# x loaded, measured and normalised inside the first attention stage, on one Trainium2 core

### What is the reference?

```python
x = x + attn_a(_layernorm(x), Wq, Wk, Wq2, Wk2, Wv, Wproj)
x = x + ffn(_layernorm(x), ...)        # 8 experts, balanced assignment
x = x + attn_b(_layernorm(x), ...)
x = x + ffn(_layernorm(x), ...)

def _layernorm(x, eps=1e-5):
    m, v = mean(x, -1), var(x, -1)
    return (x - m) / sqrt(v + eps)

def attn_a(x, Wq, Wk, Wq2, Wk2, Wv, Wproj):      # 16 heads of 8, T = 256
    q, k, q2, k2, v = (heads(x @ W.T) for W in (Wq, Wk, Wq2, Wk2, Wv))
    q, k, q2, k2 = rotary(q), rotary(k), rotary(q2), rotary(k2)
    pattern = (q . k / 8) * (q2 . k2 / 8), 0 above the diagonal   # no softmax
    return (pattern @ v) @ Wproj.T
```

### What does the change do?

The first two phases are gone as phases. Their work is done inside attention_a. Six tiles of x are loaded first, then the identity, the projection weights, the rotation table, twelve more tiles, the output weights and the masks, then the other 46 tiles in two loads, and the constants of later phases last. TensorE and ScalarE wait for separate semaphores: the identity, the five projection weights, and the nine remaining pieces. The statistics are computed in three parts (6, 12 and 46 tiles): the first before the prologue, the second within it, and the third in turns 1 to 5, where VectorE takes bn_stats of 10, 10, 10, 10 and 6 tiles between its third and fourth pair of products, and ends with the scale and shift in turn 6.

```diff
@@ -125,8 +125,6 @@
         ffn_rows = nc.dram_tensor("ffn_rows", (TOKENS, D), F32, kind="Internal").ap()
-        phase(nc, load_x, d, k)
-        phase(nc, statistics, k, "a")
         phase(nc, attention_a, d, k)
...
@@ -137,53 +135,6 @@
-def load_x(nc, sem, d, k):
-
-    loads = 4
...
 def statistics(nc, sem, k, tag, twice=False):
...
@@ -254,6 +205,9 @@
     ROOMS = 3
+    PIECES = [slice(0, 6), slice(6, 18), slice(18, 40), slice(40, TILES)]
+    PARTS_X = [slice(0, 6), slice(6, 18), slice(18, TILES)]
+    LATER = range(1, 6)
...
+        moment, gap, gap2, var, std, msum = (sb(name, [P, TILES]) for name in ("moment", "gap", "gap2", "var", "std", "msum"))
+        eps = sb("eps", [P, 1])
...
         with nc.Block() as block:
             @block.sync
             def _(sp):
+                x_dram = d["L0_attn_a_x"].rearrange("b (t p) d -> p (b t) d", p=P)
+
+                def load_x(q):
+                    sp.dma_start(k["x"][:, PIECES[q], :], x_dram[:, PIECES[q], :]).then_inc(x_loaded[q], 16)
+
+                load_x(0)
+                sp.dma_start(k["ident"][:], d["c_ident"]).then_inc(ident_loaded, 16)
                 for s in range(4):
                     side, kind = s // 2, s % 2
-                    sp.dma_start(w_qk[:, side, :, kind, :], d["w_qk"][:, s, :].rearrange("p (q e) -> p q e", q=QUADS)).then_inc(weights, 16)
-                sp.dma_start(w_v[:], d["w_v_t"]).then_inc(weights, 16)
-                sp.dma_start(w_proj[:], d["w_proj_t"]).then_inc(weights, 16)
+                    sp.dma_start(w_qk[:, side, :, kind, :], d["w_qk"][:, s, :].rearrange("p (q e) -> p q e", q=QUADS)).then_inc(qk_loaded, 16)
+                sp.dma_start(w_v[:], d["w_v_t"]).then_inc(qk_loaded, 16)
                 low, high = slice(0, Q), slice(Q, P)
                 sp.dma_start(rope[:, 0], d["c_rope"][:, 0]).then_inc(weights, 16)
                 sp.dma_start(rope[low, 1], d["c_rope"][high, 1]).then_inc(weights, 16)
                 sp.dma_start(rope[high, 1], d["c_rope"][low, 1]).then_inc(weights, 16)
+                load_x(1)
+                sp.dma_start(w_proj[:], d["w_proj_t"]).then_inc(weights, 16)
                 sp.dma_start(causal[:, 0, :], d["c_causal"][:, high]).then_inc(weights, 16)
                 sp.dma_start(causal[low, 1, :], d["c_causal"][low, low]).then_inc(weights, 16)
                 sp.dma_start(causal[high, 1, :], d["c_causal"][low, high]).then_inc(weights, 16)
                 sp.dma_start(causal[low, 2, :], d["c_causal"][low, low]).then_inc(weights, 16)
                 sp.dma_start(causal[high, 2, :], d["c_causal"][high, high]).then_inc(weights, 16)
+                load_x(2)
+                load_x(3)
+                sp.dma_start(k["gain"][:], d["L0_ffn_ln_g"].rearrange("(d a) -> d a", a=1)).then_inc(k["norm_consts"], 16)
+                sp.dma_start(k["bias"][:], d["L0_ffn_ln_b"].rearrange("(d a) -> d a", a=1)).then_inc(k["norm_consts"], 16)
+                sp.wait_ge(cent_cleared, 1)
+                sp.dma_start(k["cent"][:, 0:E], d["centroids_t"]).then_inc(k["norm_consts"], 16)
+                for name in ("digits", "weight", "before", "lanes", "place", "eighth"):
+                    sp.dma_start(k[name][:], d["c_" + name]).then_inc(k["consts"], 16)
+
+                def wide(name, n):
+                    return d[name].rearrange("(a b) -> a b", a=1).broadcast_to([P, n])
+
+                w_all, b_all = k["w_all"], k["b_all"]
...
+                    sp.dma_start(dst, src).then_inc(k["b_consts"], 16)
 
             @block.gpsimd
             def _(pool):
                 pool.memset(blank[:], 0.0).then_inc(blank_done, 1)
                 for t in (*v, *own_v):
                     pool.memset(t[:], 0.0).then_inc(cleared, 1)
-                pool.wait_ge(weights, 16 * 14)
...
@@ -447,7 +443,14 @@
-                act.wait_ge(own_done, 1)
+                def deviate(n):
+                    part = PARTS_X[n]
+                    act.wait_ge(var_done, n + 1)
+                    act.activation(std[:, part], var[:, part], ACT.Sqrt, bias=eps[:], scale=1.0 / D).then_inc(std_done, 1)
+
+                act.wait_ge(stat_step, 1)
+                deviate(0)
+                act.wait_ge(ready, 1)
                 normalise(0)
                 copy_xt(0)
                 normalise(1)
@@ -455,8 +458,10 @@
                 copy_v(0, 0)
                 copy_keys(0, 0)
                 copy_xt(1)
+                act.wait_ge(own_done, 1)
                 spread_queries(0, 0, range(4))
                 normalise(2)
+                deviate(1)
 
                 def turn(g, par, more):
                     copy_first(g, 0)
@@ -476,16 +481,53 @@
                         spread_queries(g + 1, 1 - par, (2, 3))
                     copy_first(g, 4)
                     if more >= 3:
+                        act.wait_ge(ready, 1 + (g + 3 >= PARTS_X[1].start // PER) + (g + 3 >= PARTS_X[2].start // PER))
                         normalise(g + 3)
+                    if g == LATER.stop - 1:
+                        deviate(2)
 
                 plan(turn)
                 copy_z(B - 1)
 
             @block.vector
             def _(dve):
+                link = Chain(dve, stat_step)
+                dve.memset(k["cent"][:], 0.0).then_inc(cent_cleared, 1)
+                link(dve.memset(eps[:], EPS))
+
+                def first_measure(part):
+                    for n in range(part.start, part.stop):
+                        dve.bn_stats(k["halves"][:, n, :], k["x"][:, n, :]).then_inc(x_measured, 1)
+
+                def vary(n):
+                    part = PARTS_X[n]
+                    halves = k["halves"][:, part, :]
+                    dve.wait_ge(x_measured, part.stop)
+                    dve.tensor_tensor(moment[:, part], halves[:, :, 2], halves[:, :, 5], ALU.add).then_inc(stat_step, 1)
+                    dve.tensor_tensor(gap[:, part], halves[:, :, 1], halves[:, :, 4], ALU.subtract).then_inc(stat_step, 1)
+                    dve.tensor_tensor(msum[:, part], halves[:, :, 1], halves[:, :, 4], ALU.add).then_inc(stat_step, 1)
+                    dve.wait_ge(stat_step, 6 * n + 3)
+                    dve.tensor_tensor(gap2[:, part], gap[:, part], gap[:, part], ALU.mult).then_inc(stat_step, 1)
+                    dve.wait_ge(stat_step, 6 * n + 5)
+                    dve.scalar_tensor_tensor(var[:, part], gap2[:, part], D / 4.0, moment[:, part], ALU.mult, ALU.add).then_inc(var_done, 1)
+
+                def scale(n):
+                    part = PARTS_X[n]
+                    dve.wait_ge(std_done, n + 1)
+                    dve.reciprocal(k["rstd"][:, part], std[:, part]).then_inc(stat_step, 1)
+                    dve.wait_ge(stat_step, 6 * n + 6)
+                    dve.scalar_tensor_tensor(k["shift"][:, part], msum[:, part], -0.5, k["rstd"][:, part], ALU.mult, ALU.mult).then_inc(stat_step, 1)
+                    dve.wait_ge(stat_step, 6 * n + 7)
+                    dve.sem_inc(ready, 1)
+
+                dve.wait_ge(x_loaded[0], 16)
+                first_measure(PIECES[0])
+                vary(0)
+                dve.wait_ge(ident_loaded, 16)
                 dve.tensor_reduce(own[:], k["ident"][:].rearrange("p (r j e) -> p j r e", r=4, j=4), AX.XY, ALU.add).then_inc(own_done, 1)
                 dve.tensor_reduce(sides[:], k["ident"][:].rearrange("p (t e) -> p t e", t=PER), AX.X, ALU.add).then_inc(own_done, 1)
-                dve.wait_ge(weights, 16 * 14)
+                scale(0)
+                dve.wait_ge(weights, 16 * 9)
 
                 def rotate(g, t):
                     dve.wait_ge(proj_done, PER * g + t + 1)
@@ -524,10 +566,25 @@
 
                 rotate(0, 0)
                 rotate(0, 1)
+                dve.wait_ge(x_loaded[1], 16)
+                first_measure(PIECES[1])
+                vary(1)
                 rotate(1, 0)
+                scale(1)
+
+                def later_measure(g):
+                    first, step = PARTS_X[2].start, -(-(TILES - PARTS_X[2].start) // len(LATER))
+                    part = slice(first + step * (g - LATER.start), min(first + step * (g - LATER.start + 1), TILES))
+                    if part.start <= PIECES[2].start:
+                        dve.wait_ge(x_loaded[2], 16)
+                    if part.start <= PIECES[3].start < part.stop:
+                        dve.wait_ge(x_loaded[3], 16)
+                    first_measure(part)
 
                 def turn(g, par, more):
                     product(g, 0)
+                    if g == LATER.stop:
+                        scale(2)
                     if g > 1:
                         add_x(g - 2)
                     if more:
@@ -536,6 +593,10 @@
                     if g > 1:
                         measure(g - 2)
                     product(g, 2)
+                    if g in LATER:
+                        later_measure(g)
+                        if g == LATER.stop - 1:
+                            vary(2)
                     product(g, 3)
```

(27 more changed lines are left out.)

### What did one profiled run look like?

The page is one execution under the profiler, slowest core; times in us unless marked ns, Lnnn a source line. Parts: engine busy times, 40 slices in busy tenths (PEclk is TensorE's granted clock), DMA queues, the critical chain, the costliest instruction groups (busy, mean ns, idle before and its releaser), DMA issues. The chain is left out here.

```text
span 1336.5 us, 36666 instructions
## 1 busy us (share of the span) xinstructions
PE 1045.8 (78%) x14370; PEld 725.1 (54%) x14370; DVE 843.7 (63%) x2718; ACT 665.9 (50%) x1388; POOL 741.4 (55%) x683
## 2 busy tenths in 40 slices
PE   0499999999999976359999960739995547999993
PEld 0155556565656543136777750728884214777772
DVE  4267777777777657788886105675665788888400
ACT  0277777777777745603323320846774732223340
POOL 0288888888888850026777781003441004777886
PEclk9999999999999988559999985878997757999997
DMA  6000000000000004502333335000001621334333
GB/s 179 16 3 3 3 3 3 3 3 3 3 3 3 3 3 129 160 16 49 58 60 62 76 36 134 0 0 1 1 2 41 180 69 28 54 57 74 60 61 30
DMA packets 82886, 56.01 MB, mean 42 GB/s; under 512 B 13472, under 2 KB 74144, under 8 KB 82720
## 3 DMA queue, kind: packets, MB, share of 16 engines
q1 hardware_dynamic: 60192, 36.92, 9.9%
q0 software_dynamic: 22528, 16.79, 9.4%
HBM read 28.53 MB, written 25.17 MB: 40 GB/s over the span
## 5 line engine op out<-in xcount | busy, mean ns | idle before, releaser
L510 DVE TENSOR_TENSOR patt_aa<-p_second_aa,first_aa 128x512 f32<-128x512 f32 x320 | 205.9, 685 | 124.7 <-ACT first_aa L442 75.2
L1393 POOL DMA_INDIRECT rows_e<-norm_rows,index_e x128 | 127.6, 997 | 240.5 <-DVE index_e L1109 202.7
L373 POOL TENSOR_TENSOR patt_aa<-patt_aa,causal_aa 128x512 f32<-128x512 f32 x192 | 240.7, 1280 | 34.9 <-DVE patt_aa L510 34.9
L442 ACT ACTIVATE first_aa<-p_first_aa 128x512 f32<-128x512 f32 x320 | 173.8, 595 | 113.7 <-PE p_first_aa L617 113.5
L617 PE MATMUL p_first_aa<-q_t_aa,k_t_aa 32*128 32x256 f32 (+2 forms) x1280 | 188.0, 444 | 8.5 <-ACT first_aa L442 8.5
L617 PE MATMUL p_second_aa<-q_t_aa,k_t_aa 32*128 32x256 f32 (+2 forms) x1280 | 192.7, 444 | 0.0
L1231 PE MATMUL p_h_e<-rows_t_e,w_e 128*128 128x512 f32 x256 | 136.2, 648 | 0.2
L1241 PE MATMUL p_y_e<-w_e,hid_e 128*128 128x128 f32 x1024 | 135.3, 275 | 0.0
L1309 PE MATMUL p_cnt_e<-reach_e,ones_e 128*128 128x240 bf16 x448 | 84.2, 319 | 63.9 <-DVE reach_e L1155 63.9
L617 PEld LDWEIGHTS p_first_aa<-q_t_aa,k_t_aa 32*128 32x128 f32 (+1 forms) x1280 | 85.3, 162 | 84.6 <-ACT first_aa L442 42.9
L1360 ACT ACTIVATE hid_e<-p_h_e,b_e 128x512 f32<-128x512 f32 x128 | 88.0, 687 | 79.2 <-PE p_h_e L1231 78.8
(11 more groups left out here) (266 smaller groups left out, 2124.6 us busy)
## 6 DMA issues: line engine op xcount, KB each, us to landing
norm_rows<-norm_n SPq DMA_DIRECT2D x32, 256.0 KB, 2.3
w_e<-L_ffn_w SPq DMA_DIRECT2D x32, 256.0 KB, 2.9
ffn_rows<-x SPq DMA_DIRECT2D x8, 512.0 KB, 3.2
x<-ffn_rows SPq DMA_DIRECT2D x8, 512.0 KB, 7.3
out<-x SPq DMA_DIRECT2D x8, 512.0 KB, 3.2
rows_e<-norm_rows,index_e POOLq DMA_INDIRECT x128, 2.5
b_e<-L_ffn_b SPq DMA_DIRECT2D x16, 64.0 KB, 3.8
ffn_rows<-yb_e,index_e POOLq DMA_INDIRECT x64
```

The lines of the kernel that those rows point to most:

```text
L373: pool.tensor_tensor(unit, unit, seen, ALU.mult).then_inc(masked, 1)
L442: act.activation(first[group(g, n) % 2][:, b, :], p_first[b][:], ACT.Identity).then_inc(first_copied, 1)
L510: dve.tensor_tensor(patt[of % LAG][:, b, :], p_second[unit % ROOMS][:], first[of % 2][:, b, :], ALU.mult).then_inc(patt_done, 1)
L1393: pool.indirect_dma_start(rows[lpar][:, j, :], None, norm_rows, bass.IndirectOffsetOnAxis(ap=list_of(l, lpar)[:, j:j + 1], axis=0)).then_i ...
```

### How fast was the old version?

| quantity | value |
|---|---|
| time, median of 3 runs | 1338.49 us (1336.6 to 1339.36) |
| the profiled execution | 1338.32 us, its span 1336.5 us |
| mean granted TensorE clock | 0.899 of full speed |
| PE busy | 1045.8 us (78%) |
| DVE busy | 843.7 us (63%) |
| POOL busy | 741.4 us (55%) |
| ACT busy | 665.9 us (50%) |

### What happened to the run time?

Faster: a run takes 2.4% less time than it did.

| quantity | before | after |
|---|---|---|
| time, median | 1338.01 us (1336.6 to 1339.36, 4 runs) | 1305.8 us (1304.98 to 1306.26, 4 runs) |
| ratio after to before, 95% interval | | 0.9759 (0.9742 to 0.9776) |
| the profiled execution's span | 1336.5 us | 1304.5 us |
| PE busy | 1045.8 us (78%) | 1049.0 us (80%) |
| DVE busy | 843.7 us (63%) | 843.9 us (65%) |

The change made the kernel 32.2 us faster, 2.4%.

What follows compares the result with a forecast made beforehand. Until 43.20 us TensorE was taken to wait for transfers, statistics and two barriers, then to be nearly always busy. Gain 33 us less 6 us given back is 27 us saved: 1311.5 us predicted, between 1306 and 1318.

Steps and rivals of the forecast that it cites:

- The head: Kernel start up to VectorE's first rotation: claimed to start near 13.6 us instead of 46.45, moving all that follows forward about 33 us.
- the arithmetic: Path before the first rotation: six tiles landing, bn_stats, small operations, table load, root, scale, shift, normalising, transpose to rotation; 13.6 us.
- the masks: Path of loads before the first rotation: last mask issued near 11 us and there near 13.2 us.
- What is given back: VectorE in turns 1 to 6: about 11.5 us of added measuring work makes masks and matmuls late, costing 6 us.
- the scale: Part of the measuring moved into turns 1 to 6: claimed to cost 1 us more, beside 1 us in each of five turns.
- The other side: Slower outcome: late products set the whole pipeline back, portions cost over 33 us, near 1342 us; chance 0.01 for slower by over 0.2%.
- the late products: VectorE's products delayed by measuring in turns 1 to 6; slower only if each set the whole pipeline back, over 33 us.

### Why was the prediction right in direction and too cautious in size?

**The main cause.** The kernel got 32.2 us faster (1338.01 to 1305.8 us) because VectorE's first rotation in the attention stage starts at 13.01 us instead of 46.45, and everything behind it follows: 33.4 us. The measuring that was moved into turns 1 to 6 takes 2.5 us of this back; with that measuring left out, these turns were 2.25 us shorter in sum. Two kernels in between split the 33.4 us:

| kernel | first rotation | step | ratio to the kernel before |
|---|---|---|---|
| before | 46.45 us | | 1 |
| three phases kept, the 27 later constants issued last | 39.78 us | 6.7 us | 0.9957 (0.994 to 0.9974) |
| one stage, all of x loaded and measured first | 29.51 us | 10.3 us | 0.9865 (0.9847 to 0.9884) |
| the change: six tiles first, the rest measured later | 13.01 us | 16.5 us | 0.9759 (0.9742 to 0.9776) |

The first step is a barrier that had waited for the issue of constants which nobody needed yet. The second is mostly the attention's weights and masks, which were loaded in a stage of their own: with only the constants moved, ScalarE had the first rows normalised at 28.55 us and TensorE started at 36.54, when the last mask had come, 8.0 us later. The rest goes with the barriers: ScalarE began to normalise at 27.67 us there and at 25.19 in the single stage. The third is 58 of the 64 tiles that no longer stand ahead of the first batch element; loading less first and measuring less first were not tried apart. The steps are those of the first rotation. Taken at the first copy of z, the first step is 8.0 us and the second 9.1, for with the constants moved TensorE ran part of its prologue at the faster rate.

**The head: right.** The prediction put the first rotation at 13.6 us and the gain there at 33 us; measured were 13.01 and 33.4. Its terms, scaled from the kernel before, against what was measured: issue of six tiles 0.95 us (0.43), twelve tiles 1.9 us (0.59), last mask issued near 11 us (9.87) and there 2.15 us later, at 13.2 (2.6 us later, at about 12.5), six tiles in place near 5 us (4.55), table load 1.28 us (1.28), from first transpose to rotation 3.25 us (3.30). The issues were put too long and the landing too short, and the two errors partly cancel. It called two paths, the arithmetic and the masks, about equally long, and they were: the arithmetic set the start, and the last mask was there only about 0.5 us before it. TensorE and VectorE are the engines that wait for the weights; ScalarE waits for none of them. The Trainium skill, on its page "ScalarE activation tables: per-element evaluation and per-set limits", section "What a function is on this engine", gives 1283 ns for one table load; the trace agrees with 1.28 us.

**What is given back: the step that failed.** The prediction charged 6 us in all: about 1 us in each of five turns, which is 2 us of measuring less the 1.21 us for which it saw VectorE idle there, rounded up, and 1 us for the scale. Measured are 2.5 us: 0.37, 0.24, 0.24, 0.24, 0.42 and 0.83 in turns 1 to 6 (the scale stands in the last), and 0.2 before. The prediction took the pair of products that waited 1.21 us for the one behind the portion (the bn_stats of up to ten tiles in one turn). Counted from the start of a turn that is the fifth pair; the portion stands before the fourth, which waited 1.59 us for TensorE. By starts, which leave out the modelled overlap of neighbouring operations, the free time there is 1.68 us (2.89 us from the start of the third pair to that of the fourth, less 1.21 for the third pair itself), and 1.93 us of measuring exceed it by 0.25 us, which is what a turn became longer. Put where the prediction had read, the portion cost 0.41 us a turn; doubled, 2.3 us in the first turn; cut so that both parts fit, 0.00. So even at the place that the prediction had read, its 1 us a turn was more than twice the measured cost.

**What is left of the difference.** 33.4 less 2.5 is 30.9 us, and the two traces are 30.8 us apart where attention ends. The remaining 1.2 us of the 32.0 between their spans arises behind it, where no code was changed. Over eight traces that part took 833.1 to 836.5 us, so I hold this for scatter; it was not traced to a cause. The predicted lower bound of 1306 us was missed by 0.2 us, less than that scatter, but the centre was off by 5.7 us: 3.5 by the mis-sized portions, 0.4 by the head, 0.5 because the kernel before had stood at 1338.49 us when the sum was made and was at 1338.01 in the comparison, and the rest within the scatter of the part behind attention.

**The other side: rightly held unlikely.** The prediction said that the time ends slower only if the late products cost more than 33 us, three times the 11.5 us of work, near 1342 us; its own numbers give 1338.5 - 33 + 34.5 = 1340 us. With portions of twice the length turns 1 to 6 took 13.6 us more than with single ones, and the kernel took 1318.66 us, still a ratio of 0.9863. But this run showed a cost that the prediction had not: the lower of TensorE's clock levels behind three of its waits for VectorE.

### What carries over to other kernels?

Follow the first useful instruction of the bottleneck engine back to what it waits for, and load and compute only what the first turn needs ahead of it; loads of later constants go behind, and a phase boundary is worth what its barrier waits for. Work that is moved into a tight loop is sized against the idle time that stands exactly behind its place, taken from start to start in one turn of the trace. Below it the work was free here (two parts of 1.4 and 0.6 us cost nothing), above it each extra microsecond can lengthen the turn, and waits of TensorE can be followed by a stretch at its lower clock.

### What did the runs show of the hardware?

**TensorE's clock fell behind waits for VectorE.** With the portions doubled TensorE waited 1.76, 1.77 and 1.78 us for VectorE's products at 70.16, 87.47 and 104.78 us, and each time its granted clock was then 0.50 for 3.4 us, 1.63 us lost. Behind the first doubled portion it had waited longer, 1.88 us at 54.49 us, and behind the last 1.03 us, and neither was followed by a fall, so the length of one wait does not tell whether it falls. With single portions there was no such stretch in any of the turns 1 to 6, and no such wait. The Trainium skill, page "TensorE: Matmul & The Clock Gate", section "HAM oscillation — how this bites in real kernels", tells of a loop that pays for such a fall in every iteration; here it was seen with every doubled portion but the first and the last.

**The prologue runs at about half the rate in both kernels.** Eight matmuls of one projection take 1.93 us in the prologue of the changed kernel and 1.06 us a moment later, in the timeline of TensorE:

```profile
25.54 1.93 PE L629 MATMUL p_turn_aa<-w_qk_aa,xn_t_aa 128*32 128x512 f32 x8 [2.88 <-ACT q_t_aa L425]
...
29.29 1.06 PE L629 MATMUL p_turn_aa<-w_qk_aa,xn_t_aa 128*32 128x512 f32 x8
```

The windows of both kernels show a granted clock of 1.00 there, so for the prologue the durations are the ones to read. With only the constants' issues moved, the same eight matmuls took 1.93 us at 51.43 us, and there the window from 51.4 to 53.4 us shows a granted clock of 0.50: 1.93 us belongs to the lower level. By the durations, the lower level ended at nearly the same piece of work in the kernel before and the changed one: the matmuls of this second line took 1.59 us in the kernel before, at 62.86 us, and were at the full rate soon after. The same page, section "What's actually happening", says that "the default state is throttled, and activity releases the throttle"; the durations agree.

**A small load behind large ones is slow to issue.** The identity took 3.52 us to issue behind the 64 tiles of x and 0.53 us behind six; in the changed kernel the first small load behind the 46 tiles took 5.32 us:

```profile
15.04 5.32 SPq L323 DMA_DIRECT2D gain<-L_ffn_ln_g  x1
```

Nothing waited for it there. What it would cost ahead of the first turn was not tried.
